# One gather in routing, result loads and the final store moved inside the expert block, k stores shared by ScalarE, first attention operands read in the projection block

**Profile.** How to read it: one execution, slowest core, us unless ns; L and a number is a source line. 1 busy time by engine, 2 the same in 40 slices (tenths; PEclk the granted TensorE clock), 3 DMA queues, 4 the chain that set the end, 5 groups by cost and what they waited for, 6 DMA issues and landing times. The chain is left out here.

```text
span 1451.4 us, 34894 instructions
## 1 busy us (share of the span) xinstructions
PE 1149.2 (79%) x9904; PEld 822.2 (57%) x9905; DVE 1052.6 (73%) x2300; ACT 837.2 (58%) x1983; POOL 631.5 (44%) x718
## 2 busy tenths in 40 slices
PE   4667777857599999363699898989998676999990
PEld 3356666745599999232233333333343655999990
DVE  4499999776566667584988898988990465666665
ACT  4454554553366666352178787877888434666660
POOL 0067877832477777102022222222222224777770
PEclk9689999967799999666599999999999787999995
DMA  4000000016011111376112112121110160111116
GB/s 110 0 1 2 0 0 1 1 44 233 17 51 51 52 51 49 96 229 189 26 24 39 36 26 48 25 48 26 26 25 3 44 233 17 51 51 51 51 49 181
DMA packets 81379, 81.92 MB, mean 56 GB/s; under 512 B 15890, under 2 KB 65682, under 8 KB 81270
## 3 DMA queue, kind: packets, MB, share of 16 engines
q1 hardware_dynamic: 67318, 58.50, 14.6%
q0 software_dynamic: 9728, 19.94, 4.6%
q10 hardware_dynamic: 4224, 2.10, 0.5%
HBM read 51.20 MB, written 29.23 MB: 55 GB/s over the span
## 5 line engine op out<-in xcount | busy, mean ns | idle before, releaser
L2063 DVE TENSOR_REDUCE ag_cand<-ag_pM 128x8 f32<-128x1024 f32 (+2 forms) x288 | 339.2, 1221 | 48.4 <-PE ag_pM L1890 22.6
L2019 ACT ACTIVATE ag_Pt<-ag_pS 128x512 f32<-128x512 f32 x576 | 309.3, 601 | 83.9 <-PE ag_pS L1908 78.0
L1882 PE MATMUL ag_pM<-a_k,a_q 48*128 48x128 bf16 (+3 forms) x1152 | 174.3, 292 | 30.4 <-DMA a_k<-qk_parts 18.2
L1908 PE MATMUL ag_pS<-a_q,a_k 51*128 51x512 bf16 (+3 forms) x768 | 188.5, 337 | 10.2 <-issue 9.2
L1948 PE MATMUL ag_pO<-ag_Pt,a_vg 128*32 128x256 f32 (+2 forms) x2304 | 181.1, 398 | 0.4 <-POOL ag_Pt L1837 0.4
L1837 POOL TENSOR_SCALAR_AFFINE_SELECT ag_Pt<-ag_Pt 128x512 f32<-128x512 f32 (+1 forms) x96 | 75.7, 789 | 230.9 <-ACT ag_Pt L2019 229.6
L710 POOL DMA_INDIRECT f_xg<-h_rows,f_source x152 | 147.3, 969 | 61.1 <-issue 32.3
L1908 PEld LDWEIGHTS ag_pS<-a_q,a_k 51*128 51x128 bf16 x768 | 56.6, 95 | 139.1 <-ACT ag_Pt L2019 112.1
L1882 PEld LDWEIGHTS ag_pM<-a_k,a_q 48*128 48x128 bf16 x1152 | 65.2, 98 | 53.6 <-DVE ag_cand L2063 29.4
L1353 DVE SCALAR_TENSOR_TENSOR f2e_act_r<-f2e_pA,f2e_w,f2e_gl 128x128 f32<-128x128 f32 x228 | 66.0, 345 | 35.9 <-ACT f2e_gl L1313 35.8
L1225 POOL DMA_INDIRECT results<-f1e_yb,f_row x76 | 75.4, 993 | 33.5 <-issue 20.4
(11 more groups left out here) (345 smaller groups left out, 2764.5 us busy)
## 6 DMA issues: line engine op xcount, KB each, us to landing
f_W<-in_We SPq DMA_DIRECT2D x8, 1152.0 KB, 10.4
qk_parts<-aq_part SPq DMA_DIRECT2D x16, 384.0 KB, 2.9
a_q<-qk_parts SPq DMA_DIRECT2D x32, 192.0 KB, 3.7
a_k<-qk_parts SPq DMA_DIRECT2D x32, 192.0 KB, 4.3
f_We<-in_We SPq DMA_DIRECT2D x8, 576.0 KB, 11.2
aq_back<-results SPq DMA_DIRECT2D x16, 256.0 KB, 3.1
qk_parts<-aq_part SPq DMA_DIRECT2D x16, 256.0 KB, 3.5
st_back<-results SPq DMA_DIRECT2D x16, 256.0 KB, 5.7
```

Of the source, the lines that this page charges most:

```text
L1882: t = nc.tensor.matmul(pM[p][:, r, at * P:(at + count) * P], q[s][rows, j, qt * P:(qt + 1) * P], k[s][rows, j, first * P:(first + count) * ...
L1908: return nc.tensor.matmul(out[:, at * P:at * P + n], k[s][lanes, j, kt * P:(kt + 1) * P], q[s][lanes, j, tiles.start * P:tiles.stop * P], ...
L2019: nc.scalar.activation(Pt[u % UNIT_SLOTS][:, r, :], pS[slot][:], ACT.Exp, scale=SCALE).then_inc(s_taken, 1)
L2063: nc.vector.tensor_reduce(out, src, AX, ALU.max).then_inc(m_taken, 1)
```

**Timings so far.**

| | us |
|---|---|
| time, median of three runs | 1464.84 |
| the three runs | 1464.84, 1452.68, 1465.88 |
| profiled execution, own time | 1453.18 |
| its span | 1451.4 |
| TensorE busy (matmul) | 1149.2 |
| VectorE busy | 1052.6 |
| ScalarE busy | 837.2 |
| GpSimd busy | 631.5 |

**Computes.**

```python
def ffn(x, ...):                       # called twice
    xf = x.reshape(-1, 128)            # 4096 tokens
    ys = geglu(xf @ Ws1 + bs1) @ Ws2 + bs2              # shared expert
    top_val, top_idx = top_k((xf @ Wr + br) / 1.5, 2)   # 2 of 12 experts
    top_w = softmax(top_val)
    yE = geglu(xf @ We1[e] + be1[e]) @ We2[e] + be2[e]  # for each e
    return ys + sum over the two chosen of top_w * yE
def attention(x, ...):
    q, k, v = split(x @ attn_w.T + attn_b)              # 16 heads of 8
    probs = softmax(where(causal, k.q / sqrt(8), -10000), over k)
    return (probs @ v) @ out_w.T + out_b
x = u
x = x + mamba(layernorm(x));  x = x + ffn(layernorm(x))
x = x + attention(layernorm(x));  x = x + ffn(layernorm(x))
```

**Change tried.**

- The routing block gathers one tile; the expert block's GpSimd issues the other three first.
- In the expert block SyncE waits for the last scatters and loads results there: after the first mixture the first two steps of the projection block (into a shared tile), after the second all eight steps.
- The `store` block is gone; its additions and output stores stand at the end of the second expert block.
- In the last two steps of the projection block ScalarE issues the three k side stores, after its loop, and SyncE the three q side stores.
- GpSimd reads the operands of groups 0 and 1 in the projection block, once the first two steps' parts are stored; the attention block's SyncE no longer issues these eight loads. Each of these two groups has a semaphore of its own.

```diff
@@ -835,8 +835,7 @@
             for s in range(2):
                 pool.wait_ge(h_out[s], STEPS // 2 * 16)
             pool.wait_ge(route, ROUTE_SOURCE)
-            for j in range(UNROLL):
-                gather(nc, sh, j)
+            gather(nc, sh, 0)
...
+        if sh.out is not None:
+            back = sb("back", [P, STORE_STEPS, TOP, GROUP, D])
+            stored = [ctx.enter_context(nc.semaphore(f"{tag}e_stored{n}")) for n in range(STORE_STEPS)]
+            added = ctx.enter_context(nc.semaphore(f"{tag}e_added"))
+            x_out = ctx.enter_context(nc.semaphore(f"{tag}e_x_out"))
...
+        @block.sync
+        def _(sp):
+            for s in range(2):
+                sp.wait_ge(y_out[s], BEFORE + HALF * 16)
+            if sh.out is None:
+                for n in range(2):
+                    load_results(sp, sh, sh.back[:, n], n, sh.loaded[n])
+            else:
+                for n in range(STORE_STEPS):
+                    load_results(sp, sh, back[:, n], n, stored[n])
+
         @block.gpsimd
         def _(pool):
             def gather_behind(j):
                 pool.wait_ge(xT_psum, j - UNROLL + 1)
                 gather(nc, sh, j)
 
+            for j in range(1, UNROLL):
+                gather(nc, sh, j)
...
+            if sh.out is not None:
+                for n in range(STORE_STEPS):
+                    act.wait_ge(added, (n + 1) * GROUP * TOP)
+                    act.dma_start(rows(sh.out)[:, n * GROUP:(n + 1) * GROUP, :],
+                                  sh.X[:, n * GROUP:(n + 1) * GROUP, :]).then_inc(x_out, 16)
+                act.wait_ge(x_out, STORE_STEPS * 16)
...
+            if sh.out is not None:
+                for n in range(STORE_STEPS):
+                    dve.wait_ge(stored[n], RESULT_LOADS)
+                    add_results(nc, dve, sh, back[:, n], n, added)
...
+    sh.out = None
...
+    sh.out = sh.result
...
+def load_operands(eng, sh, g, s, landed):
+
+    for r in range(2):
+        lanes = slice(r * HALF_ROWS, r * HALF_ROWS + TERMS)
+        for dst, w in ((sh.q[s], 0), (sh.k[s], 1)):
+            eng.dma_start(dst[lanes, :, :], sh.qk_groups[w, ds(g, 1), r].rearrange("a j x n -> x (a j) n")).then_inc(landed, 16)
...
-        back = [sb(f"back{s}", [P, TOP, GROUP, D]) for s in range(2)]
+        back = [sh.back[:, s] for s in range(2)]
...
-        loaded = [sem(f"loaded{s}") for s in range(2)]
+        loaded = sh.loaded
...
+        def put_parts(eng, b, s, sides):
+
+            for p in range(3):
+                first, count = Q_PARTS.index(p), Q_PARTS.count(p)
+                assert K_PARTS[first:first + count] == tuple(range(count))
+                q_part = part[s][:, 0, p:p + 1, :].broadcast_to([P, count, HALF_SEQ])
+                for w, src in enumerate((q_part, part[s][:, 1, 0:count, :])):
+                    if w not in sides:
+                        continue
+                    dst = sh.qk_dram[w, ds(b, 1), :, :, first:first + count, s * HALF_SEQ:(s + 1) * HALF_SEQ]
+                    eng.dma_start(dst.rearrange("a h i j n -> (a h i) j n"), src).then_inc(parts_out[s], 16)
+
         @block.sync
         def _(sp):
-            for n in range(2):
-                load_results(sp, sh, back[n], n, loaded[n])
...
-
...
+                    put_parts(sp, b, s, (0,) if isinstance(n, int) else (0, 1))
...
+            for s in range(2):
+                pool.wait_ge(parts_out[s], OUTS)
+            for g in range(2):
+                load_operands(pool, sh, g, g, sh.qk_first[g])
...
+            for n in range(STEPS - 2, STEPS):
+                act.wait_ge(low_ready, n + 1)
+                put_parts(act, n // 2, n % 2, (1,))
...
-                for r in range(2):
-                    rows = slice(r * HALF_ROWS, r * HALF_ROWS + TERMS)
-                    for dst, w in ((q[s], 0), (k[s], 1)):
-                        sp.dma_start(dst[rows, :, :], sh.qk_groups[w, ds(g, 1), r].rearrange("a j x n -> x (a j) n")).then_inc(qk_in[s], 16)
...
-                    load(g + 2, (s + 2) % OPERANDS)
+                    load_operands(sp, sh, g + 2, (s + 2) % OPERANDS, qk_in[(s + 2) % OPERANDS])
...
-            load(0, 0)
-            load(1, 1)
             put_max(0, 0)
...
-                            pe.wait_ge(qk_in[(s + 2) % OPERANDS], loads * 64)
+                            pe.wait_ge(qk_in[(s + 2) % OPERANDS], (loads - (0 if (s + 2) % OPERANDS == 2 else 1)) * 64)
...
-            pe.wait_ge(qk_in[0], 64)
+            pe.wait_ge(sh.qk_first[0], 64)
             for i in range(STEPS_G):
                 maxima(0, i, i, i % MAX_SLOTS)
-            pe.wait_ge(qk_in[1], 64)
+            pe.wait_ge(sh.qk_first[1], 64)
...
+        sh.qk_in = [ctx.enter_context(nc.semaphore(f"a_qk_in{s}")) for s in range(OPERANDS)]
+        sh.qk_first = [ctx.enter_context(nc.semaphore(f"a_qk_first{s}")) for s in range(2)]
...
-def store(nc, sh, out):
-
-    with ExitStack() as ctx:
-        sb, _, sem = alloc(nc, ctx, "st")
-        STEPS = TILES // GROUP
-        back = sb("back", [P, STEPS, TOP, GROUP, D])
-        loaded = [sem(f"loaded{n}") for n in range(STEPS)]
-        added = sem("added")
-        x_out = sem("x_out")
-        block = ctx.enter_context(nc.Block())
-
-        @block.sync
-        def _(sp):
-            for n in range(STEPS):
-                load_results(sp, sh, back[:, n], n, loaded[n])
-
-        @block.vector
-        def _(dve):
-            for n in range(STEPS):
-                dve.wait_ge(loaded[n], RESULT_LOADS)
-                add_results(nc, dve, sh, back[:, n], n, added)
-
-        @block.scalar
-        def _(act):
-            with act.Fori(0, STEPS) as n:
-                act.wait_ge(added, (n + 1) * GROUP * TOP)
-                act.dma_start(rows(out)[:, ds(n * GROUP, GROUP), :], sh.X[:, ds(n * GROUP, GROUP), :]).then_inc(x_out, 16)
-            act.wait_ge(x_out, STEPS * 16)
...
+        sh.back = sh.big[:, 0:2 * TOP * GROUP * D].rearrange("p (s k j d) -> p s k j d", s=2, k=TOP, j=GROUP)
+        sh.loaded = [ctx.enter_context(nc.semaphore(f"loaded{s}")) for s in range(2)]
...
-        store(nc, sh, out)
```

More of the change, by code:

```diff
@@ L1395 @@
 EXPERT_LOADS = 10
+STORE_STEPS = TILES // GROUP
 EARLY = 3
@@ L1659, in attn_groups @@
         pO = ps("pO", [P, HALF_SEQ])
-        qk_in = [sem(f"qk_in{s}") for s in range(OPERANDS)]
+        qk_in = sh.qk_in
         vg_ready = sem("vg_ready")
@@ L1768, in _ @@
         def _(sp):
-            def load(g, s):
-                for r in range(2):
-                    rows = slice(r * HALF_ROWS, r * HALF_ROWS + TERMS)
-                    for dst, w in ((q[s], 0), (k[s], 1)):
-                        sp.dma_start(dst[rows, :, :], sh.qk_groups[w, ds(g, 1), r].rearrange("a j x n -> x (a j) n")).then_inc(qk_in[s], 16)
             def put_max(g, s):
@@ L2177, in program @@
         sh = Shared()
+        sh.result = out
         sh.X = sb("X", [P, TILES, D])
```

**Predicted.** Stage ends, where no engine computes and DMAs and block meetings chain, were taken to cost time in full: 9 + 5.8 + 3.6 = 18.4 us. That gave 1435 from the profiled execution, 1446 from the median; predicted 1441, range 1429 to 1452.

**Outcome.** Run time went down by 1.1%.

The changed kernel takes 1443.11 us (median of nine runs, 1437.27 to 1447.18) against 1460.15 us (nine runs of the kernel before, 1452.68 to 1468.47). The ratio is 0.9888 with a 95% interval of 0.9863 to 0.9914: 1.1% faster, some 16 us.

A forecast was written before the change was run, and what follows sets the result against it.

The forecast's parts named there:

- Start of attention: Attention block's start: groups 0 and 1 already in SBUF save about 8 us, shared last stores 1 us; 9 together.
- the first matmul would start with the block: Attention block: with groups 0 and 1 in SBUF, PE can start a few tenths after the block, saving about 8 us.
- reading batch 0 early costs nothing: Projection block: batch 0 is stored long before, so its early operand loads were given no cost against about 8 us saved.
- sharing the last stores between SyncE and ScalarE saves 1 us: Projection block's end: SyncE's 18 stores last until 677.93; with ScalarE taking k stores, six end near 677, saving 1 us.
- Results: Ends of both expert mixtures: SyncE waiting for scatters in the same block saves 2.9 us each, 5.8 together.
- Routing: Routing block's end, both mixtures: with one gather it can end 2.8 us sooner, net 1.8 us each, 3.6 together.
- The late tiles: Expert block's start: tiles 1 to 3 arrive later, giving about 1 us of the routing gain back.
- The slower way: Attention: maxima beside GpSimd's bias additions, denser work lowering TensorE clock, 2% or 14 us; slower by over 1%: 0.04.
- 1469: Attention's slower case: with the clock loss of 14 us and the gathers late, the kernel would end near 1469 us.

**Why the prediction was right on the whole, and where its terms missed.**

The prediction was 1441 us, in a range of 1429 to 1452. That is 18.4 us less than a time before of about 1459, set between the profiled execution (1453) and the median of three (1465); the median of nine came to 1460. The kernel measured 1443.11 us, 0.9888 of the time before (0.9863 to 0.9914), about 16 us less. That the total came so near is in part luck: one term was given back for more than half of its size, one small term was worth nothing, and two others brought 3 us more than forecast.

**The main cause.** The kernel had stretches where one block ends and the next begins in which no engine computes and only a short chain runs: a DMA lands, the engines meet, the next DMA is issued, it lands. The change takes links out of this chain. The loads of results and the first operand loads of attention are issued ahead of the meeting (at the end of the kernel the meeting is gone altogether), and three of four gathers no longer stand ahead of it. By the traces the results gained 7.5 us (last scatter to first addition 9.85 to 6.47 us and 10.21 to 6.10), the gathers 4.9 (first gather to first scatter 16.70 to 13.69 and 15.52 to 13.58), and the first operands of attention 8.1 (last part of q and k to first matmul 14.73 to 6.62), of which 5.1 were lost in the block ahead. That is 15.4 us of the 17.6 by which everything behind the state-space layer became shorter; the rest lies in stretches that the change does not touch. With each part undone alone, its stretches came back: last scatter to first addition 10.0 and 10.1 us, first gather to first scatter 16.1 and 15.6, last part to first matmul 14.8. The whole times agree in direction only (0.9937, 0.9946 and 0.9940 of the time before against 0.9888): their three differences add up to 23 us, more than the whole change gains, so they do not price the parts.

What stays open is the state-space layer, which has the same instructions in both kernels: it took 305.5 and 309.0 us in two executions before and 312.6 to 316.0 in six of changed kernels.

**Start of attention: forecast 9 us, 8.1 measured, and 5.1 lost in the block before.** That the first matmul would start with the block was right: it starts 0.04 us behind GpSimd's first instruction. Two steps failed.

- *That reading batch 0 early costs nothing.* The prediction looked only at when the data are stored. GpSimd's eight loads, 1.5 MB, go out in the middle of a block whose stores already kept the 16 DMA engines busy for 73% of the time (627 to 637 us in the kernel before), at some 340 GB/s while they ran. A load of results issued 2.5 us behind them took 8.1 us to land, where 3.1 was usual, and VectorE waited 4.4 us for it. Every later step starts later by that, so the projection block took 84.32 us, not 79.26, and 84.25 to 84.85 in three further kernels with the early loads. With the operand loads moved back into the attention block it took 80.22 us and that wait was gone; with them issued after step 5 it took 79.46. The loads are also dear for their bytes: alone at the start of attention before, they moved 173 GB/s from 682 to 690 us with the engines 8 to 9 tenths busy or more, half the rate of the stores. Why was not tried. The Trainium skill, page "DMA: Bandwidth & Descriptors", section "Queues, rings and completion order", says that each DMA engine takes turns among the queues that have work for it, a packet at a time. The 8.1 us landing agrees with that, but no run here separates turn taking from a plain lack of bandwidth.
- *That sharing the last stores between SyncE and ScalarE saves 1 us.* The prediction took the end of issue (677.93 us) for what ends the block. Issue did end sooner, 2.3 us behind the last part in place of 4.2, but the block began 6.5 us behind the last part in both kernels. With all stores issued by SyncE, the stretch from the last part to the first matmul was 6.51 us, with two engines 6.62: no difference. The last step's stores alone keep the 16 DMA engines busy for 4.9 us at some 340 GB/s. The Trainium skill says of this, "Trainium Kernel Development and Optimization", section "Key Constraints": "issuing from several engines concurrently only saves the sequencer's issue time". The trace agrees, and here that time was hidden behind the bytes.

**Results: forecast 5.8 us, measured 7.5.** The mechanism was right and the size was off. The prediction took 1.0 us of issue plus 2.3 us of landing from the 6.2 and 6.5 us between the last scatter and the first load. The 2.3 us already count from the start of the scatter: with SyncE waiting in the same block the first load follows 2.3 us behind the scatter's start, so the rest is 3.9 and 4.2 us, not 2.9. In the first mixture only 3.4 of the 3.9 show, since the first addition (594.37) waits for the block's start (594.25) and no longer for the load.

**Routing: forecast 3.6 us, measured 4.9 (4.4 against the kernel with the gathers put back).** The prediction took VectorE's last work for what ends the routing block once three gathers are gone, and so had 2.8 us per mixture. VectorE's end did not set the block's. The first matmul comes 3.1 to 3.3 us behind the start of the last gather, with four gathers and with one, and after the change 1.1 us behind VectorE. So the gain is that of three gathers, which start 1.2 to 1.5 us apart: 3.9 us in both mixtures (7.15 to 3.25 and 6.99 to 3.10). The late tiles gave back 0.9 us in the first mixture and 1.9 in the second (first matmul to first scatter 9.52 to 10.42 and 8.52 to 10.45), where 1 was forecast for each.

**The slower way did not come.** The first maxima run beside GpSimd's bias additions, but from its first matmul to the first row store of the next mixture attention took 444.39 us, 445.06 before, with a mean granted clock of 0.93 in both, and 0.50 in both in its first 10 us. The price named for it was also too high: that stage is 445 us long and not some 700, so 2% of it is 9 us, and 1441 with 14 more is 1455; no term named leads to 1469.

**What to carry to other kernels.**

Where two blocks meet and the first thing behind the meeting is a DMA, let the engine that issues it wait in the block before for the data alone: with the results this gave 3.4 and 4.1 us. Ahead of the meeting leave only what the next block's first instruction needs: three gathers moved behind it gave 3.9 us, of which 0.9 to 1.9 came back as later tiles. Before a prefetch is put into an earlier block, look at the DMA view of that block, and at the rate at which the prefetch itself moves, here half that of the stores. In a full block put the prefetch behind the last load that an engine waits for, and count what it takes from stores that end the block (2.3 us here). Two issuing engines help only where issue is longer than the bytes take.

**What the runs showed of the hardware.**

A meeting of the engines costs very different times. At the end of the first expert block SyncE sees the last scatter landed at 590.16 us, and the next block's first instructions are at 594.25, 4.1 us later. SyncE was done issuing at 592.2, and that it now issues there hardly moves the meeting: the next block begins 6.4 us behind the start of the last scatter, 6.2 before. Timeline after:

```profile
590.16 2.02 SPq L1403 DMA_DIRECT2D all_big<-results  x4
594.25 0.34 SPq L1542 DMA_DIRECT2D a_mask<-in_mask_parts  x1
...
594.37 1.14 DVE L1418 SCALAR_TENSOR_TENSOR all_X<-all_big,all_gate,all_X 128x128 f32<-128x128 f32 x4 [6.80 <-PEq L1148]
```

At the start of attention before, the DMA engines fell idle at about 679.3 us and the block began at 680.19, 0.9 us later. In the first case GpSimd, which issued the scatters, waits for them too; in the second it had had nothing to do for a long time. The routing block points the same way (the next block's first matmul 3.1 to 3.3 us behind GpSimd's last gather, 16 times out of 16). Whether GpSimd's late arrival is the cause was not tried.

The DMA engines can be nearly as busy with half the bytes. Stores of parts ran at some 340 GB/s with the engines 9 tenths busy or more; the eight operand loads, alone from 682 to 690 us in the kernel before, at 173 GB/s with the engines 8 to 9 tenths busy or more.

The stretch at the start of the kernel moves between executions: the same instructions up to the first row store took 305.5 and 309.0 us in two executions of the kernel before. A difference of two spans is therefore worth less than stretches cut at the same instructions.
